# A decoder layer on one core: masked key blocks built by ScalarE instead of GpSimd, and the third norm written straight into three routed rows

## The edit

- ScalarE writes kblk itself: four activations from PSUM, one for each column of hmask4 as scale. kT and GpSimd's product are gone.
- In ScalarE's step this comes behind p1's exponentials and the gate's exponential; before, the copy to kT came ahead of them. After the loop the order stays: keys, then queries.
- VectorE writes the third norm into xrow, of which there are three now (sloti too); xn3 and GpSimd's copy of it are gone.
- GpSimd's step begins with the scatter of tile n-4 and ends with the keys' sum; xbo and xbout are computed behind x1, and xbout1 has two buffers.

```diff
-        xbout1 = sb("xbout1", [P, D])
+        xbout1 = [sb(f"xbout1_{k}", [P, D]) for k in range(2)]
-        kT = sb("kT", [P, 2, P])
-        xn3 = sb("xn3", [P, D])
-        sloti = [sb(f"sloti{k}", [P, TOPK], I32) for k in range(2)]
-        xrow = [sb("xrow", [P, ROW])[:], prob[:, 2 * SIP:2 * SIP + ROW]]
+        sloti = [sb(f"sloti{k}", [P, TOPK], I32) for k in range(3)]
+        xrow = [sb("xrow0", [P, ROW])[:], prob[:, 2 * SIP:2 * SIP + ROW], sb("xrow2", [P, ROW])[:]]
...
@@ GpSimd
             def next_xbout(t):
                 pool.wait_ge(S["x1_done"], t + 1)
                 if first(t):
                     pool.wait_ge(S["xw_in"], 80)
-                else:
-                    pool.wait_ge(S["x2_done"], t)
-                pool.tensor_tensor(xbout1[:], tile_of(xres, t), xbout_s[:], op=ALU.add).then_inc(S["xbout_done"], 1)
+                if t >= 2:
+                    pool.wait_ge(S["x2_done"], t - 1)
+                pool.tensor_tensor(xbout1[t % 2][:], tile_of(xres, t), xbout_s[:], op=ALU.add).then_inc(S["xbout_done"], 1)
...
-            def row(t):
+            def token(t):
-                pool.wait_ge(S["xn3_done"], t + 1)
-                if t >= 2:
-                    pool.wait_ge(S[f"scattered{t % 2}"], t // 2 * 16 * TOPK)
-                pool.tensor_copy(xrow[t % 2][:, 0:D], xn3[:]).then_inc(S["row_done"], 1)
-                pool.tensor_copy(xrow[t % 2][:, D:D + 1].bitcast(I32), tokid[:, t:t + 1]).then_inc(S["tok_done"], 1)
+                if t >= 3:
+                    pool.wait_ge(S[f"scattered{t % 3}"], t // 3 * 16 * TOPK)
+                pool.tensor_copy(xrow[t % 3][:, D:D + 1].bitcast(I32), tokid[:, t:t + 1]).then_inc(S["tok_done"], 1)
...
             def step(n, live):
-                a, b, c, d = n, n - 1, n - 2, n - 3
-                if live(3):
-                    keep(d)
-                    row(d)
-                if live(0):
-                    pool.wait_ge(S["ks_done"], n + 1)
-                    pool.tensor_tensor(kr[:], kr[:], ks[:], op=ALU.add).then_inc(S["ksum_done"], 1)
+                b, d = n - 1, n - 3
+                if live(4):
+                    scatter(n - 4)
                 if more(n):
                     if first(n - 1):
                         pool.wait_ge(S["c1_in"], 176)
                     next_xbo(n + 1)
                 if live(1):
                     next_xbout(b)
-                if live(0):
-                    pool.wait_ge(S["kT_ev"], n + 1)
-                    if not first(n):
-                        pool.wait_ge(S["turned_done"], n)
-                    pool.tensor_tensor(kblk[:].rearrange("p f b h k -> p (f b) h k"),
-                                       kT[:].rearrange("p f (b k) -> p (f b) k", k=SEQ)[:, :, None, :].to_broadcast([P, 4, 4, SEQ]),
-                                       hmask4[:, None, :, None].to_broadcast([P, 4, 4, SEQ]), op=ALU.mult).then_inc(S["kblk_done"], 1)
                 if live(3):
-                    scatter(d)
+                    keep(d)
+                    token(d)
+                pool.wait_ge(S["ks_done"], n + 1)
+                pool.tensor_tensor(kr[:], kr[:], ks[:], op=ALU.add).then_inc(S["ksum_done"], 1)

             loop1(pool, step)
+            scatter(T - 4)
+            next_xbout(T - 1)
             keep(T - 3)
-            row(T - 3)
-            next_xbout(T - 1)
+            token(T - 3)
             keep(T - 2)
-            row(T - 2)
+            token(T - 2)
             scatter(T - 3)
             scatter(T - 2)
             keep(T - 1)
-            row(T - 1)
+            token(T - 1)
             scatter(T - 1)
@@ ScalarE
             def rotated_keys(t):
                 act.wait_ge(S["kTp_done"], t + 1)
-                if not first(t):
-                    act.wait_ge(S["kblk_done"], t)
-                act.activation(kT[:].rearrange("p f q -> p (f q)"), B7[:, D:2 * D], ACT.Copy).then_inc(S["kT_ev"], 1)
+                if first(t):
+                    act.wait_ge(S["hmask4_done"], 1)
+                else:
+                    act.wait_ge(S["turned_done"], t)
+                for h in range(4):
+                    act.activation(kblk[:].rearrange("p f b h k -> p (f b) h k")[:, :, h, :],
+                                   B7[:, D:2 * D].rearrange("p (f k) -> p f k", k=SEQ), ACT.Copy,
+                                   scale=hmask4[:, h:h + 1]).then_inc(S["kblk_done"], 1)
...
                 if live(1):
                     queries_in(b)
-                    rotated_keys(b)
                 if live(0):
                     for h in range(2):
...
                        act.activation(p1[r, r], B5[r, r], ACT.Exp, bias=nmx1[r, :], scale=ASCALE,
                                        accum_out=sum1[r, :]).then_inc(S["p1_done"], 1)
                 if live(3):
                     exp_gate(d)
+                if live(1):
+                    rotated_keys(b)
                 if n < 3:
                     rsqrt(0, n + 1)
@@ VectorE
             def normalised(k, t):
-                if k == 2 and not first(t):
-                    dve.wait_ge(S["row_done"], t)
-                ln_step4(k, t, (xn1, xn2, xn3)[k], ("xn1_done", "xn2_done", "xn3_done")[k])
+                if k == 2 and t >= 3:
+                    dve.wait_ge(S[f"scattered{t % 3}"], t // 3 * 16 * TOPK)
+                ln_step4(k, t, (xn1, xn2, xrow[t % 3][:, 0:D])[k], ("xn1_done", "xn2_done", "xn3_done")[k])
...
@@ TensorE
-                        pe.wait_ge(S["kT_ev"], a)
+                        pe.wait_ge(S["kblk_done"], 4 * a)
                     pe.matmul(B7[:, 0:D], p1T[:], u1[:], start=True, stop=True).then_inc(S["pr1_done"], 1)
...
-                    transpose2(B6, xn3).then_inc(S["xn3Tp_done"], 1)
+                    transpose2(B6, xrow[c % 3]).then_inc(S["xn3Tp_done"], 1)
```

More of the change, by code:

```diff
@@ L210, in decoder_kernel @@
         o2 = qr[:]
-        st_x = xn3[:, 0:6 * T].rearrange("p (t s) -> p t s", s=6)
+        st_x = xn3T_all[:, T - 1, 0:6 * T].rearrange("p (t s) -> p t s", s=6)
         probT_flat = probT[:].rearrange("p c q -> p (c q)")
@@ L229, in decoder_kernel @@
             "ctxK_in ctxV_in cw_done dn_done eidf_done eidx_done fin_add fin_step gate_done hmask4_done inj_done kT1_ev "
-            "ksum_done kTp_done kT_ev kblk_done kp_done ks_done lex_done lmx_done lnv0 lnv1 lnv2 lsh_done mT_ev mTp_done avT_step "
+            "ksum_done kTp_done kblk_done kp_done ks_done lex_done lmx_done lnv0 lnv1 lnv2 lsh_done mT_ev mTp_done avT_step "
             "macc_done max_done mhi_done mlo_done msel_done mx1_done nmx1_done nt0 nt1 nt2 o2T_ev "
             "out_done p1T_ev p1Tp_done p1_done u_done u_ev fold_step bo2_done pads_done pos_in posT_done pr1_done "
-            "pre_done prob_done qsum_done qTp_done qT_ev q_done qkv1_done qs_done r_step row_done rs00 rs01 rs02 "
-            "rstd0 rstd1 rstd2 rsum1_done rw_in s1_done s_done saT_done scattered0 scattered1 sdn_done sel_done sg_done "
+            "pre_done prob_done qsum_done qTp_done qT_ev q_done qkv1_done qs_done r_step rs00 rs01 rs02 "
+            "rstd0 rstd1 rstd2 rsum1_done rw_in s1_done s_done saT_done scattered0 scattered1 scattered2 sdn_done sel_done sg_done "
             "sil_done slot4_done slotE_done slotf_done slots_done supg_done supu_done sw_in t_step "
@@ L376, in _ @@
             sp.wait_ge(S["tab_done"], 1)
-            sp.wait_ge(S["scattered0"], 8 * TOPK * T)
-            sp.wait_ge(S["scattered1"], 8 * TOPK * T)
+            for k in range(3):
+                sp.wait_ge(S[f"scattered{k}"], (T + 2 - k) // 3 * 16 * TOPK)
             for k in range(RING):
@@ L461, in keep, with scatter @@
                 pool.tensor_copy(tile_of(xn3T_all, t), xn3T[:]).then_inc(S["xn3T_kept"], 1)
-            def row(t):
-                pool.wait_ge(S["xn3_done"], t + 1)
-                if t >= 2:
-                    pool.wait_ge(S[f"scattered{t % 2}"], t // 2 * 16 * TOPK)
-                pool.tensor_copy(xrow[t % 2][:, 0:D], xn3[:]).then_inc(S["row_done"], 1)
-                pool.tensor_copy(xrow[t % 2][:, D:D + 1].bitcast(I32), tokid[:, t:t + 1]).then_inc(S["tok_done"], 1)
-            def scatter(t):
-                pool.wait_ge(S["row_done"], t + 1)
+            def token(t):
+                if t >= 3:
+                    pool.wait_ge(S[f"scattered{t % 3}"], t // 3 * 16 * TOPK)
+                pool.tensor_copy(xrow[t % 3][:, D:D + 1].bitcast(I32), tokid[:, t:t + 1]).then_inc(S["tok_done"], 1)
+            def scatter(t):
+                pool.wait_ge(S["xn3_done"], t + 1)
                 pool.wait_ge(S["tok_done"], t + 1)
@@ L477, in scatter @@
                 for k in range(TOPK):
-                    pool.indirect_dma_start(routed, bass.IndirectOffsetOnAxis(ap=sloti[t % 2][:, k:k + 1], axis=0),
-                                            xrow[t % 2], None).then_inc(S[f"scattered{t % 2}"], 16)
+                    pool.indirect_dma_start(routed, bass.IndirectOffsetOnAxis(ap=sloti[t % 3][:, k:k + 1], axis=0),
```

(18 more changed lines are left out.)

## The computation

```python
x = x + attn(_layernorm(x), Wq, bq, Wk, bk, Wv, bv, Wo, bo)      # 16 heads, one shared K/V head of 128, no mask
x = x + xattn(_layernorm(x), ctx, pos, pos, Wq, Wkv, Wout, bout)
x = x + ffn(_layernorm(x), gate_w, expert_up_w, expert_down_w, shared_up_w, shared_down_w)

def xattn(x, ctx, pos_map, ctx_pos_map, ...):                    # 32 heads of 8
    q = apply_axial_rope((x @ Wq).reshape(b, n, 32, 8), pos_map)
    k, v = split(ctx @ Wkv, 2)                                   # k rotated as q is
    w = softmax(einsum('bqhd,bkhd->bhqk', q, k) / sqrt(8))
    return einsum('bhqk,bkhd->bqhd', w, v) @ Wout + bout

def ffn(x, ...):                                                 # 16 experts in 4 groups: best 2 groups, best 4 experts
    cw = combine_weights(x, gate_w)
    out = sum_e cw[:, e] * (swiglu(x @ up[e].T) @ down[e].T)
    return out + swiglu(x @ shared_up.T) @ shared_down.T
```

## Where the time went without the edit

| | us |
|---|---|
| median of 3 runs | 579.89 |
| lowest, highest | 579.02, 580.11 |
| profiled execution: its time, its span | 579.09, 577.3 |
| TensorE busy | 490.5 (85%) |
| VectorE busy | 352.1 (61%) |
| ScalarE busy | 247.5 (43%) |
| GpSimd busy | 271.9 (47%) |
| mean granted clock of TensorE | 0.958 |

### Its profile

One profiled execution on the slowest core, in us unless ns is written; L12 is line 12 of the kernel. 1 busy time (PEld: TensorE's weight loads), 2 busy tenths in 40 slices (PEclk: granted clock), 3 DMA queues, 4 the chain that ended last, 5 costly groups with the idle time before them and its releaser, 6 DMA issues. The chain is left out here.

```text
span 577.3 us, 15312 instructions
## 1 busy us (share of the span) xinstructions
PE 490.5 (85%) x4995; PEld 377.9 (65%) x4996; DVE 352.1 (61%) x1276; ACT 247.5 (43%) x700; POOL 271.9 (47%) x270
## 2 busy tenths in 40 slices
PE   0557879999999999999979668999999999999920
PEld 0436657777777777777857555777777777777710
DVE  2765898888988889888896862333333333333325
ACT  2224435665556655556544412343433434343400
POOL 1322125644456444464445351646666665666630
PEclk9997999999999999999988969999999999999975
DMA  7620221223312223122244123778777666666669
GB/s 227 194 97 7 66 68 58 88 77 96 105 58 89 84 90 105 59 88 87 86 140 141 40 79 79 127 142 154 132 119 115 111 109 102 110 107 110 90 140 335
DMA packets 56779, 62.22 MB, mean 108 GB/s; under 512 B 7664, under 2 KB 51088, under 8 KB 56720
## 3 DMA queue, kind: packets, MB, share of 16 engines
q1 hardware_dynamic: 39984, 39.95, 23.4%
q0 software_dynamic: 14448, 19.31, 20.4%
q10 hardware_dynamic: 2288, 2.18, 1.2%
HBM read 33.18 MB, written 28.23 MB: 106 GB/s over the span
## 5 line engine op out<-in xcount | busy, mean ns | idle before, releaser
L1639 PE MATMUL scores<-up_s,xn1T 128*128 x316 | 106.6, 460 | 0.7 <-ACT xn1T L742 0.7
L529 POOL DMA_INDIRECT acc<-yspace,xspace x40 | 62.5, 1562 | 50.8 <-DVE yspace L1224 33.5
L1648 PE MATMUL scores<-down_s,xn2T 88*128 x316 | 82.2, 382 | 0.6 <-ACT xn2T L750 0.6
L1219 DVE TENSOR_TENSOR xn<-xn,scores 128x176 f32<-128x176 f32 x79 | 26.6, 337 | 89.6 <-ACT xn L746 89.6
L529 POOL DMA_INDIRECT acc<-yspace,probT x39 | 60.7, 1557 | 37.9 <-DVE yspace L1224 21.6
L491 POOL TENSOR_TENSOR kr<-kr,ks 128x256 f32<-128x256 f32 x16 | 11.6, 723 | 114.6 <-DVE ks L1122 114.6
L1639 PEld LDWEIGHTS scores<-up_s,xn1T 128*128 128x128 f32 x316 | 53.7, 190 | 17.7 <-issue 0.9
L1648 PEld LDWEIGHTS scores<-down_s,xn2T 88*128 88x128 f32 x316 | 53.7, 190 | 6.2 <-issue 0.8
L750 ACT ACTIVATE xn2T<-scores 88x256 f32<-88x256 f32 x79 | 29.9, 379 | 56.8 <-PE scores L1655 56.8
L746 ACT ACTIVATE xn<-scores 128x176 f32<-128x176 f32 x79 | 25.0, 317 | 64.7 <-PE scores L1639 64.7
L1342 PE MATMUL scores<-xn3T_all,sup_s 128*128 128x128 f32 x360 | 48.4, 288 | 2.7 <-POOL xn3T_all L461 2.7
(11 more groups left out here) (234 smaller groups left out, 1041.9 us busy)
## 6 DMA issues: line engine op xcount, KB each, us to landing
up_s<-in_upw SPq DMA_DIRECT2D x16, 352.0 KB
xspace<-routed SPq DMA_DIRECT2D x40, 136.5 KB
probT<-routed SPq DMA_DIRECT2D x39, 136.5 KB, 2.5
acc<-zeros SPq DMA_DIRECT2D x34, 128.0 KB, 3.0
down_s<-in_downw SPq DMA_DIRECT2D x16, 176.0 KB
routed<-pad SPq DMA_DIRECT2D x17, 136.5 KB, 3.2
xn3T_all<-acc SPq DMA_DIRECT2D x4, 512.0 KB, 6.4
out<-xres SPq DMA_DIRECT2D x4, 512.0 KB, 4.2
```

What stands on the lines that cost most here:

```text
L529: pool.indirect_dma_start(acc[k % 2], bass.IndirectOffsetOnAxis(ap=xg[k][:, D:D + 1].bitcast(I32), axis=0), y[k], None, compute_op=ALU.add ...
L1219: dve.tensor_tensor(act_, sil, SB[0][:, INTER:2 * INTER], op=ALU.mult).then_inc(S["a_done"], 1)
L1639: last = pe.matmul(SB[0][:, 0:2 * INTER], xgT[:, h * P:h * P + P], up_s[:, bass.ds(e, 1), h, :].rearrange("p a n -> p (a n)"), start=h == ...
L1648: last = pe.matmul(SB[1 + 2 * (k % 2)][:, 0:D], aT[:, h, :], down_s[:, bass.ds(e, 1), h, :].rearrange("p a n -> p (a n)"), start=h == 0, s ...
```

## Expected

The prediction took VectorE to set the pace in the token-tile loop. Its terms, -2.65 + 1.65 + 0.85 - 0.35, summed to -0.5 us, taken as -0.7, giving 579.2 us, range 577.0 to 581.8.

## Timing with the edit

New time over old: 1.0071, so slower.

| | before | after |
|---|---|---|
| median, us | 579.02 (11 runs) | 582.99 (11 runs) |
| lowest, highest | 575.22, 580.90 | 580.76, 584.41 |
| profiled execution's span, us | 577.3 | 580.5 |

The ratio of after to before is 1.0071, 95% interval 1.0048 to 1.0094: slower by 0.7%, about 4 us, above the predicted range.

A forecast was written before the change was run, and what follows sets the result against it.

The forecast's parts named there:

- the length of the four evictions: ScalarE's step: four key evictions, priced by the 0.28 us spacing of two copies, end about 1.25 us after they start.
- the largest term of the sum: Loop over the token tiles: 0.2 us gained a step for twelve steps and 0.25 in the one before, 2.65 us.
- VectorE sets the pace, and the exponentials come 0.26 us sooner: Token-tile loop: with kT's copy moved behind p1's exponentials, VectorE, which sets the pace, goes on about 0.26 us sooner.
- The prediction's own strongest way to slower: ScalarE's evictions take 0.4 us or more start to start, silu holds VectorE, 582 us; chance of slower overall 0.24.
- The silu ends just in time: Steady step: silu behind the evictions ends near 200.6 us, VectorE's product wants it at 200.61; 0.2 us gained a step.
- In the second and third step 1.0 and 0.65 us are lost: Loop start: the first norm's logarithm and root stand behind four evictions while VectorE needs them; 1.0 and 0.65 us lost.
- After the loop 0.85 us: Behind the loop: keys are evicted ahead of xn2T, so the queries VectorE waits for come about 0.85 us later.
- The dropped row copy gives back 0.35 us: Before the last scatter: dropping the 0.4 us row copy gives back 0.35 us.

## Afterwards

### Why the prediction was wrong

The prediction was 579.2 us, a gain of 0.1%; measured were 583.0 us, a loss of 0.7% (0.5 to 0.9%).

The main cause of the loss is one that the prediction named and priced too low. In the second and third step of the loop VectorE needs, right behind the sums of p1's exponentials, the logarithm and root that ScalarE computes for the next tile's first norm. The change puts four key evictions (copies of the keys out of PSUM into the masked blocks) of 1.57 us in all ahead of these two small instructions. VectorE's wait for them grew from 0.30 to 1.76 us in the second step and from 0.30 to 1.75 in the third, 2.9 us together. Two runs show that this is the cause, both against before timed again at 580.34 us: with only these instructions put back ahead of the evictions the changed kernel took 579.05 us, 0.2% below before (interval 0.4% below to equal); and the kernel before with four idle copies put ahead of them, in those two steps and nowhere else, took 585.02 us, 0.8% above (0.5 to 1.1%).

The step of the prediction that failed is the length of the four evictions, 1.25 us forecast and 1.57 measured. Through it the largest term of the sum, a gain of 2.65 us in thirteen steps, came out as a loss: 0.8 us in the last eleven of them. No other term missed by so much. The same 0.32 us also made the delay in the second and third step dearer.

Point by point:

- *VectorE sets the pace, and the exponentials come 0.26 us sooner.* Right. VectorE's wait for their sums fell from 1.40 to 1.13 us in every steady step.
- *Four evictions of ScalarE end 1.25 us after they start.* Wrong, and this is the step that failed first. They took 1.56 to 1.57 us. The sum took the 0.28 us from start to start of two plain copies as the price of an eviction whose scale is a column in SBUF. One of these took 475 ns by itself where the plain copy of the same 256 columns took 379; the new ones also write in pieces of 64 columns, and no run separates that from the scale. The Trainium skill, "ScalarE: Activation LUTs", section "What ACT_TABLE_LOAD costs", says that each [128,1] pointer operand adds about 93 ns to an ACTIVATE and that neighbours overlap by about as much. The measured 96 ns agree, and so does the overlap: about 0.10 us for the plain copies (379 ns long, 0.28 us apart) and 0.11 for the four (475 ns long, 0.36 us apart). The prediction's own strongest way to slower wanted 0.4 us or more from start to start and gave 582 us. At 0.36 us its condition was not quite met, yet what it said of the silu and of the steps came true.
- *The silu ends just in time, so each step gains 0.2 us.* Wrong by the same mis-sized term. The silu started 4.33 us behind the eviction of xn2T instead of 3.01, VectorE waited 0.31 us for it in each of eleven steps and 0.50 in the last, and the steady step went from 17.96 to 18.01 us instead of to 17.76. The 0.31 us of the wait are what the evictions took beyond their 1.25 us. With the silu and its table load put ahead of the evictions as well, the wait vanished, the step fell to 17.61 us, and the kernel took 574.71 us, 1.0% below before (0.6 to 1.4%). The forecast gain was there to be had: ten steps took 3.55 us less than before. In the change it was spent in the next queue place of the same engine.
- *In the second and third step 1.0 and 0.65 us are lost.* The place was right, the size was not. The 1.0 fits 1.25 us of evictions less the 0.26 us by which the exponentials come sooner; for the smaller 0.65 the prediction gave no working. Measured: the wait for the root grew by 1.46 and 1.45 us, the wait for the sums shrank by 0.06 and 0.26, a net 1.40 and 1.19 us, 2.6 us where 1.65 were forecast. Nothing covered the third step: VectorE had waited 0.84 us for the exponentials there in the kernel before already.
- *After the loop 0.85 us.* About right: 0.70 us more from x1 of tile 15 to the last product for the queries.
- *The dropped row copy gives back 0.35 us.* Hardly seen: 0.12 us in the last part of the first stage. The kernel with GpSimd's new order and the three rows, but ScalarE as before, took 580.08 us, a ratio of 0.9997 (0.9981 to 1.0012). This half of the change is not the cause of the loss; a gain of 0.35 us would be hidden in that interval and is not shown.

The measured terms, from the profiled executions: 3.5 us by x1 of tile 4, 0.8 us in eleven steps, 0.7 us at the last queries, 0.1 us back. Of the first 3.5 us, 2.6 are the net of the two waits for the root and those for the sums ahead of them. The rest is mixed. In the second step 1.55 us more passed between x1 of tile 0 and the sums of tile 1, ahead of any eviction, and this part is not made by the change: the kernel before with the four copies, which runs the same instructions up to that point, took as long there (8.37 us against 8.40, where before took 6.85), and so did the kernel with GpSimd's part alone (8.42). In all three TensorE took 1.67 to 1.76 us on the way for four matmuls that had taken 1.03 before; the third step, in turn, was 1.9 us shorter than before. Taken together, the second and third step lasted 28.9 to 32.2 us in the four kernels without the delay and 34.0 and 34.2 us in the two with it.

The timed gap between the changed kernel and the one with the first norm ahead is about 0.9%, 5.4 us, more than the 2.9 us of the two waits. The surplus of some 2.5 us is about as large as half the widths of the two intervals together. A lower clock behind the delay may have a part in it: averaged over the timed executions, the mean granted clock was 0.954 for the changed kernel (11 runs) and 0.952 for before with four copies (6), and 0.956 to 0.960 for the four kernels without the delay. The single runs overlap, and no run separates this part, so the surplus is left open.

### What to carry to other kernels

Moving work behind the instruction that the bounding engine waits for gives only what the next consumer in the same queue can spare: list everything behind the new place, in the first and last steps as well as in the steady one, and price each wait from the step in which it occurs. A delay in two steps of sixteen cost 2.9 us here, almost what the exponentials, 0.27 us earlier, could give in twelve. Price a new instruction by a row with the same kinds of operands, not by the nearest plain copy.

### What the runs showed of the hardware

Stretches at half of TensorE's clock fell in other places from kernel to kernel in the first 90 us, where its matmuls are sparser (in the kernel before it was busy for 5.95 of 10.90 us in the second step, and for 16.84 of 17.95 in a steady one). The scores' matmuls of the third step in the profile after (the granted clock was 0.50, the 1.2 GHz level, from 62 to 64 us):

```profile
61.46 2.01 PE L1300 MATMUL scores<-kblk,qT 32*64 32x256 f32 x32
```

The same group before took 1.12 us:

```profile
59.87 1.12 PE L1307 MATMUL scores<-kblk,qT 32*64 32x256 f32 x32
```

It was tempting to blame the longer idle time ahead of it (3.94 us against 2.69). But the kernel with the first norm ahead, idle for only 2.49 us at that place, ran the group in 2.02 us too, and so did the kernel with GpSimd's part alone, idle for 2.69 us as before was, in 2.01. Such a stretch in one trace can't be put down to a change by itself. Nor is the delay cleared by this: over many runs the two kernels with it had the lowest mean granted clock (0.952 and 0.954 against 0.956 to 0.960). The Trainium skill, "TensorE: Matmul & The Clock Gate", section "What's actually happening", says that the number of slow matmuls differs from run to run of one and the same kernel. The traces agree as far as single traces of different kernels can show it. Four of the six have the slow group and two (before, and the one with norm and silu ahead, 1.12 us each) have not. And the kernel before and the same with four copies added run the same instructions until the copies begin near 38 us, yet the same four matmuls, just ahead, took 1.03 us in the one and 1.67 in the other:

```profile
31.52 1.03 PE L1315 MATMUL bank<-wu_s,xn1T 128*128 128x256 f32 x4
33.45 1.67 PE L1320 MATMUL bank<-wu_s,xn1T 128*128 128x256 f32 x4
```
